# First values' bias moved into layer two's query bias, values evacuated by ScalarE, and the start of a cross-attention kernel laid out anew

## Chip, cores and metric

The kernel runs on the 8 cores of one Trainium2 chip, each with two of the sixteen sequences; the cores exchange nothing. The metric is the device time of the slowest core in microseconds, the median of several executions.

## The reference, cut to what matters

```python
def _mha(xq, xk, xv, Wq, bq, Wk, bk, Wv, bv, Wo, bo, causal):
    q = einsum('bsd,hde->bhse', xq, Wq) + bq      # 16 heads of 16 elements
    k = einsum('bsd,hde->bhse', xk, Wk) + bk
    v = einsum('bsd,hde->bhse', xv, Wv) + bv
    scores = einsum('bhqe,bhke->bhqk', q, k) * scale
    ...                                            # causal mask in the first layer
    w = softmax(scores)
    out = einsum('bhqk,bhke->bhqe', w, v)
    return out.transpose(...).reshape(...) @ Wo + bo

n = layernorm(x)
h = _mha(n, n, n, Wq1, bq1, Wk1, bk1, Wv1, bv1, Wo1, bo1, causal=True)
x = x + _mha(h, ctx, ctx, Wq2, bq2, Wk2, bk2, Wv2, bv2, Wo2, bo2, causal=False)
# then x = x + FFN of 8 experts, weighted by the two best gate scores, of layernorm(x)
```

x and the context are (16, 256, 256) in float32. The rows of a softmax sum to one, so a bias on the values passes through the first attention unchanged, as a constant row.

## The kernel before, in words

Every factor of a product is split in a high part (a rounded float32r copy, made by ScalarE) and a low part (the difference, made by VectorE or GpSimd); a product of 256 by 256 is then twelve TensorE instructions, of high by high, high by low and low by high. `weight_high` and `weight_low` split the weights in the order of `WEIGHTS`; two weights share one load of 512 KB (`load_weights`), into places that come free only when the two before in them are split. `POOL_SPLITS` lists the weights whose low part is GpSimd's.

The order of all engines is written out by hand in **ticks**. Each engine's block loops over the ticks and does what belongs to it, in program order, and waits for semaphores where it must; a tick has no length of its own. `S_START` and `T_START` place the 64 scores and the 64 shifted, transposed scores, eight to a half of the heads; `VALUES_AT` the products of probabilities with values; `JOBS_AT` all other TensorE products. A job's result is evacuated by ScalarE and VectorE in the same tick, or, if it is in `LATE`, in the next. `SPLITS_AT` says when ScalarE makes a high part (the low part follows a tick later, `LOWS_LATER`), `LOADS_AT` when the sync queue loads a pair of weights. Negative ticks are the start. Three PSUM banks go round among the jobs (`banks_of_jobs`), so a job also waits for the evacuation of the job three before it.

Layer one: `xt` transposes the normalised x, `k1`, `q1`, `v1` are its keys, queries (two halves each, so `("k1", 1)` is the second half of sequence 0's keys) and values. `fill_keys` and `first_queries` or `fill_queries` move them by DMA into stacked tiles; `fill_keys` first waits for `minus_set`, two fills of the key tile by GpSimd. A score of layer one is followed by two VectorE instructions (`row_max`), `mt` transposes the maxima of eight heads, `maxima` puts them into the stack by DMA, and from then on the shifted scores can run and ScalarE's `exponent` after them; GpSimd masks the diagonal blocks. `exponent(0)` writes into `prob`, whose first parts hold the raw context, so it waits for `ctx_split`, which GpSimd raises once for each sequence, and for `foldb`.

The **fold**: the output product of layer one and the query product of layer two are one, WQO = Wo1 Wq2 (job `fold`), and the output bias goes through it into layer two's query bias (job `foldb`, added into `bias`, from which four small DMAs make `q_bias[:, 1]` at tick `FOLDED_BIAS`). `k2`, `v2`, `q2` are layer two's keys, values and queries.

`v1` is evacuated by VectorE, at line 765, which adds the bias row:

```python
ins = nc.vector.tensor_tensor(val[q][:, t, :, 0:HD],
                              g[:, t, :].rearrange("p (h e) -> p h e", h=H),
                              rows[:, row, :].rearrange("p (h e) -> p h e", h=H), ALU.add)
```

`keep_warm` runs products of zeros on TensorE, `WARM_UP` of them at the start and the counts of `WARM_AFTER` behind the tick named. GpSimd's `split_gate` splits the gate weights and the second FFN bias at tick `GATE_SPLIT`; it waits for their loads.

Of the kernel before, what the change touches and what calls it, by code (L numbers as in the profile page):

```python
# [76 lines left out]
S_START = (0, 9, 17, 25, 43, 53, 63, 71)  # L77
T_START = (13, 22, 30, 41, 58, 66, 75, 84)
BOTH_HALVES = (0, 1)
WARM_UP = 20  # L80
WARM_AFTER = {-19: 6, 3: 1, 4: 1, 5: 1, 6: 1, 7: 1, 8: 1}
# [93 lines left out]
def build(nc, x, ctxT, watt, w12, wg, bcol, brow, b2, const, out):  # L175
    ctx = ExitStack()
    with ctx:
# [970 lines left out]
```

## Time and profile before

| | us |
|---|---|
| median of 3 runs (164.27 to 166.46) | 164.32 |
| the profiled execution, its own time | 163.76 |
| its slowest core's span, first to last instruction | 162.0 |
| spans of the 8 cores | 158.8 to 162.0 |
| TensorE busy | 148.4 (92%) |
| VectorE busy | 104.9 (65%) |
| ScalarE busy | 93.6 (58%) |
| GpSimd busy | 73.2 (45%) |

The profile shows one execution, on its slowest core (core 4), and times run from that core's first instruction. The execution's own time holds 1.7 us around the span. PE is TensorE, PEld its weight loads, DVE is VectorE, ACT ScalarE, POOL GpSimd, SP the sync engine; a q behind the name is the engine's queue, where DMAs are issued. A busy share is a mean over stages of different kinds; the stages are what to read.

### The profile page before, as it was taken

What the parts mean: (1) busy time and instruction counts of PE and PEld (TensorE: products, weight loads), DVE (VectorE), ACT (ScalarE), POOL (GpSimd) and SP (SyncE); (2) the same over time, 40 slices, a digit from 0 to 9 for tenths busy, and PEclk for the clock granted to TensorE, in tenths of its full rate; (3) what the DMA queues carried; (4) which work ended last, traced back from release to release, by engine and by line L of the source; (5) the groups of instructions that cost most, each with busy time, mean ns of one, the idle gap of its engine ahead of it and who ended that gap; (6) DMA issues with size and microseconds to landing.
All of it is one profiled execution on the core that took longest, in us unless ns stands there. A gap on an engine that the chain in (4) does not pass through costs nothing.

```text
span 162.0 us, 3395 instructions; the slowest of 8 cores (158.8 to 162.0 us)
## 1 busy us (share of the span) xinstructions
PE 148.4 (92%) x1220; PEld 128.7 (79%) x1220; DVE 104.9 (65%) x324; ACT 93.6 (58%) x186; POOL 73.2 (45%) x89
## 2 busy tenths in 40 slices
PE   6969869849979999999999999999999999999991
PEld 5759659838758788768868775889999999999990
DVE  5477549948899936998698756315766737542442
ACT  7444433555866978646697668694433544646330
POOL 8778823597896975606000001036333433633500
PEclk9999999995999999999999999999999999999999
DMA  3895979952243635751410000000000000200001
GB/s 100 194 270 161 282 169 298 308 198 49 89 151 116 196 130 192 259 155 52 164 36 0 2 6 2 0 0 4 0 0 4 2 0 0 69 0 0 0 4 65
DMA packets 15324, 15.10 MB, mean 93 GB/s; under 512 B 1771, under 2 KB 14411, under 8 KB 15307
## 3 DMA queue, kind: packets, MB, share of 16 engines
q1 hardware_dynamic: 14795, 14.03, 29.4%
q10 hardware_dynamic: 512, 0.85, 1.6%
q8 instruction: 10, 0.16, 0.5%
q14 instruction: 7, 0.06, 0.1%
HBM read 7.98 MB, written 0.52 MB: 52 GB/s over the span
## 4 chain that ended last, share of the span: by engine, by line
PE 69%; DMA 11%; DVE 7%; SPq 4%; ACT 3%; issue 2%; ACTq 0%; DVEq 0%
PE g_bank L878 22%; PE s_bank L878 11%; PE t_bank L1055 9%; PE s_bank L1042 8%; PE o_bank L1076 8%; DMA prob<-in_ctxT 4%; DMA prob<-in_watt 4%; PE g_bank L886 4%; DMA sums<-in_w 3%; SPq L365 3%; DVE mx L702 2%; PE g_bank L997 2%; SPq L389 1%; PE g_bank L1003 1%; DVE w_down L672 1%
## 5 line engine op out<-in xcount | busy, mean ns | idle before, releaser
L544 ACT ACTIVATE prob<-t_bank 128x384 f32<-128x384 f32 (+1 forms) x64 | 32.8, 543 | 11.0 <-PE t_bank L1055 9.4
L1042 PE MATMUL s_bank<-stack_k,stack_q 128*128 128x256 f32 x128 | 29.6, 317 | 5.1 <-DVE mx L709 3.1
L1042 PEld LDWEIGHTS s_bank<-stack_k,stack_q 128*128 128x128 f32 x128 | 20.2, 195 | 10.8 <-DVE mx L709 3.7
L1055 PE MATMUL t_bank<-stack_q,stack_k 128*128 128x256 f32 x128 | 26.6, 299 | 0.4 <-DMA stack_q<-mrow 0.3
L518 POOL TENSOR_TENSOR staging_q<-raw_own,staging_q 128x512 fp32r<-128x512 f32 x10 | 12.9, 1293 | 23.1 <-ACT staging_q L618 22.9
L702 DVE TENSOR_REDUCE mx<-s_bank 128x2 f32<-128x512 f32 x32 | 20.7, 685 | 2.7 <-PE s_bank L1042 2.5
L1055 PEld LDWEIGHTS t_bank<-stack_q,stack_k 128*128 128x128 f32 x128 | 20.0, 197 | 2.6 <-ACT prob L544 1.6
L878 PE MATMUL g_bank<-act_t,w_up 128*128 128x256 f32 x132 | 17.7, 285 | 0.0
L878 PEld LDWEIGHTS g_bank<-act_t,w_up 128*128 128x128 f32 x132 | 16.5, 191 | 0.7 <-issue 0.4
L513 POOL TENSOR_SCALAR_AFFINE_SELECT prob<-prob 128x256 f32<-128x256 f32 x32 | 13.7, 444 | 4.6 <-ACT prob L544 4.3
L1076 PE MATMUL o_bank<-prob,val 128*32 128x256 f32 (+1 forms) x256 | 15.4, 358 | 0.0
L709 DVE CUSTOM_DVE_ANT_0 s_bank<-s_bank,cst 128x256 f32<-128x256 f32 x32 | 14.8, 463 | 0.0
L442 POOL TENSOR_TENSOR rstd<-rstd,power 128x2 f32<-128x2 f32 x4 | 2.8, 699 | 25.9 <-DVE rstd L684 25.9
L793 DVE SCALAR_TENSOR_TENSOR sums<-g_bank,wexp,sums 128x256 f32<-128x256 f32 x20 | 8.7, 479 | 8.2 <-PE g_bank L878 8.0
L868 PE MATMUL o_bank<-staging_q 128*128 128x512 f32 x32 | 10.9, 479 | 1.4 <-POOL staging_q L446 1.4
L886 PE MATMUL g_bank<-act_t,w_att 128*128 128x256 f32 x72 | 10.1, 285 | 2.0 <-DVE act_t L731 2.0
L878 PE MATMUL g_bank<-w_down,staging_q 128*128 128x256 f32 x84 | 11.4, 285 | 0.0
L886 PEld LDWEIGHTS g_bank<-act_t,w_att 128*128 128x128 f32 x72 | 9.1, 190 | 2.8 <-DVE w_att L672 1.7
L518 POOL TENSOR_TENSOR o_t<-x_in,o_t 128x512 fp32r<-128x512 f32 x5 | 6.4, 1290 | 10.4 <-ACT o_t L618 10.4
L613 ACT ACTIVATE raw_own<-g_bank,bias 128x256 f32<-128x256 f32 x14 | 5.9, 471 | 8.5 <-PE g_bank L878 7.1
L706 DVE CUSTOM_DVE_ANT_0 s_bank<-s_bank,cst 128x128 f32<-128x128 f32 x32 | 9.6, 301 | 1.5 <-PE s_bank L1042 1.1
L878 PEld LDWEIGHTS g_bank<-w_down,staging_q 128*128 128x128 f32 x84 | 10.6, 192 | 0.0
(152 smaller groups left out, 285.4 us busy)
## 6 DMA issues: line engine op xcount, KB each, us to landing
stack_k<-w_down SPq DMA_DIRECT2D x24, 128.0 KB, 2.7
sums<-in_w SPq DMA_DIRECT2D x4, 512.0 KB, 4.5
raw_own<-in_w SPq DMA_DIRECT2D x4, 512.0 KB, 4.0
prob<-in_watt SPq DMA_DIRECT2D x3, 512.0 KB, 6.5
stack_q<-staging_q SPq DMA_DIRECT2D x12, 128.0 KB, 2.1
stack_q<-staging_q ACTq DMA_DIRECT2D x3, 256.0 KB, 4.4
stack_q<-staging_q SPq DMA_DIRECT2D x3, 256.0 KB, 3.4
x_in<-in_x SPq DMA_DIRECT2D x2, 256.0 KB, 4.3
```

Of the source, the lines that this page charges most:

```text
L513: nc.gpsimd.affine_select(out=diagonal, in_=diagonal, compare_op=ALU.is_ge, fill=0.0, base=0, pattern=[[0, 2], [1, P]], channel_multiplier ...
L518: nc.gpsimd.tensor_tensor(hid[number % HIDDEN][:, LO], relu[number % HIDDEN][:], hid[number % HIDDEN][:, HI], ALU.subtract).then_inc(hid_l ...
L544: nc.scalar.activation(prob[:, h % HALF, low:], t_bank[n % 2][:, low:], ACT.Exp, scale=HD ** -0.5) \
L702: nc.vector.tensor_reduce(mx[q][:, :, col:col + 1], s[:, :].rearrange("p (c k) -> p c k", c=2), AX.X, ALU.max).then_inc(max_done, 1)
L706: nc.vector.tensor_tensor_reduce(out=s[:, 0:P], in0=s[:, 0:P], in1=cst[:, CAUSAL + P:CAUSAL + 2 * P], scale=1.0, scalar=-3e38, op0=ALU.add ...
L709: nc.vector.tensor_tensor_reduce(out=s[:, S:2 * S], in0=s[:, S:2 * S], in1=cst[:, CAUSAL:CAUSAL + 2 * P], scale=1.0, scalar=-3e38, op0=ALU ...
L868: nc.tensor.matmul(o_bank[:], zeros[:, 0:P], zeros, start=True, stop=True)
L878: last = nc.tensor.matmul(g[:, o * D:(o + 1) * D], still[:, a, c, o * P:(o + 1) * P], moving[:, b, c, :], start=(c == 0 and a == b), stop= ...
L886: last = nc.tensor.matmul(g[:, 0:S], weights[:, a, c, o * P:(o + 1) * P], data[:, b, c, :], start=(c == 0 and a == b), stop=(c == C2 - 1 a ...
L1042: return nc.tensor.matmul(s_bank[g % 2][:, c * S:(c + 1) * S], stack_q[q][:, at(h), c * P:(c + 1) * P], stack_k[q][:, at(h), h % 2, :], st ...
L1055: return nc.tensor.matmul(t_bank[n % 2][:, col:col + S], stack_k[u % B][:, at(h), h % 2, c * P:(c + 1) * P], stack_q[u % B][:, at(h), :], ...
L1076: last = nc.tensor.matmul(o_bank[32 * i:32 * i + 32, lo:base + S], val[q][:, c, h, :], src, start=(c == 0), stop=(c == 1), skip_group_chec ...
```

## The change

The bias of the first values is no longer added to the values. Instead a new job, `biasv`, multiplies it with both parts of the folded weight WQO at tick 27, and VectorE adds the two columns to `q_bias[:, 1]`. With that, `v1` is a plain copy, which ScalarE now makes. The bias comes as a column by a small DMA (`v_bias`); `rows` no longer loads its first row.

The first pair of weights has the key weights first; key and query weights are loaded by a DMA each, with a semaphore each, and only the key weights are split before the ticks. The loads of rows, context, second weights, gate and fold are placed at ticks -7 to -3, the first expert's load at -1, and many jobs, splits and warm-ups at other ticks. `fold` moves from tick -3 to 7, `foldb` to 9, the split of the gate to -5.

```diff
-S_START = (0, 9, 17, 25, 43, 53, 63, 71)
-T_START = (13, 22, 30, 41, 58, 66, 75, 84)
+S_START = (0, 8, 17, 25, 43, 53, 63, 71)
+T_START = (13, 22, 30, 41, 57, 66, 75, 84)
-WARM_UP = 20
-WARM_AFTER = {-19: 6, 3: 1, 4: 1, 5: 1, 6: 1, 7: 1, 8: 1}
+WARM_UP = 14
+WARM_AFTER = {-19: 8, -5: 2, -4: 1, -3: 1, -2: 2, -1: 1, 2: 2, 3: 2, 4: 1, 8: 2, 13: 1, 16: 1, 19: 2}
 JOBS_AT = {
-    -19: [("xt", 0)], -5: [("k1", 0)], -4: [("k1", 1)],
-    -3: [("q1", 0), ("q1", 1), ("xt", 1), ("foldb", 0), ("fold", 0)], -1: [("k1", 2), ("k1", 3)],
-    1: [("v1", 0)], 3: [("q1", 2)], 4: [("q1", 3)], 6: [("v1", 1)],
-    9: [("mt", 0)], 10: [("k2", 0)], 11: [("k2", 1)], 17: [("mt", 1)], 25: [("mt", 2)], 27: [("hd", 0)],
+    -19: [("xt", 0)], -6: [("k1", 0)], -5: [("k1", 1)], -4: [("q1", 0)], -3: [("q1", 1), ("xt", 1)], -1: [("k1", 2)],
+    0: [("k1", 3)], 1: [("v1", 0)], 3: [("q1", 2)], 4: [("q1", 3)], 6: [("v1", 1)], 7: [("fold", 0)], 8: [("mt", 0)],
+    9: [("foldb", 0)], 10: [("k2", 0)], 11: [("k2", 1)], 17: [("mt", 1)], 25: [("mt", 2)], 27: [("biasv", 0), ("hd", 0)],
...
-WEIGHTS = [("att", n) for n in (WQ1, WK1, WV1, WK2, WV2, WO2)] + [(m, e) for e in range(E) for m in ("up", "down")]
+WEIGHTS = [("att", n) for n in (WK1, WQ1, WV1, WK2, WV2, WO2)] + [(m, e) for e in range(E) for m in ("up", "down")]
-EARLY_SPLITS = 2
-POOL_SPLITS = {3, 5, 6, 7, 8, 9, 10, 13, 15, 17, 18, 19}
+EARLY_SPLITS = 1
+POOL_SPLITS = {3, 4, 5, 6, 7, 8, 9, 10, 13, 14, 16, 17, 18, 19}
 SPLITS_AT = {
-    -3: [2], 2: [3], 8: [4, 5], 9: [6], 12: [7], 15: [8], 18: [9], 20: [10], 21: [11], 27: [12], 29: [13], 32: [14],
+    -19: [1], -3: [2], -1: [3], 4: [4, 5, 6, 7], 13: [8], 18: [9], 20: [10], 21: [11], 27: [12], 29: [13], 30: [14],
...
-LOADS_AT = {5: [3], 12: [4], 17: [5], 21: [6], 25: [7], 35: [8], 38: [9], 54: [10]}
+LOADS_AT = {-1: [3], 5: [4], 9: [5], 26: [6], 28: [7], 35: [8], 38: [9], 55: [10]}
-LN1_STATS, LN1_NORM = -5, -3
-CTX_SPLIT = (3, 7)
-CTX_LOAD, GATE_SPLIT, B2_REST = -2, 10, 13
-FOLDED_BIAS = 15
+LN1_STATS, LN1_NORM = -9, -4
+CTX_SPLIT = (1, 5)
+ROWS_LOAD, FOLD_LOAD = -7, -3
+CTX_LOAD, GATE_SPLIT, B2_REST = -4, -5, 6
+FOLDED_BIAS = 9
...
             load_x(0)
-            load_weights(0)
+            sp.dma_start(raw_pair(0)[:, WK1], watt[WK1].rearrange("(c p) n -> p c n", p=P)).then_inc(w_in[0], DMA_INC)
             sp.dma_start(cst[:, 0:P], const[:, 0:P]).then_inc(ident_in, DMA_INC)
             sp.dma_start(bias[:], bcol).then_inc(bias_in, DMA_INC)
+            sp.dma_start(raw_pair(0)[:, WQ1], watt[WQ1].rearrange("(c p) n -> p c n", p=P)).then_inc(queries_in, DMA_INC)
...
-            sp.dma_start(rows[:], brow.partition_broadcast(P)).then_inc(rows_in, DMA_INC)
-            load_fold()
...
+                if ROWS_LOAD == tick:
+                    sp.dma_start(rows[:, 1:3], brow[1:3].partition_broadcast(P)).then_inc(rows_in, DMA_INC)
+                if FOLD_LOAD == tick:
+                    load_fold()
+                    sp.dma_start(v_bias[:], brow[0].rearrange("(c p) -> p c", p=P),
+                                 allow_slow_non_contiguous=True).then_inc(v_bias_in, DMA_INC)
...
+                elif name == "v1":
+                    act.wait_ge(val_set[number], 1)
+                    nc.scalar.activation(val[number][:, :, :, 0:HD], g.rearrange("p t (h e) -> p t h e", h=H),
+                                         ACT.Copy).then_inc(read[name], 1)
...
                         if name == "q2" and number == 0:
-                            act.wait_ge(read["foldb"], 1)
+                            act.wait_ge(read["biasv"], 1)
...
+                elif name == "biasv":
+                    dve.wait_ge(q_bias_in, (1 + PAIRS) * DMA_INC)
+                    nc.vector.tensor_tensor(q_bias[:, 1, :], psum[:, 0:2], q_bias[:, 1, :], ALU.add) \
+                        .then_inc(read[name], 1)
...
+                elif name == "biasv":
+                    pe.wait_ge(read["fold"], 1)
+                    pe.wait_ge(v_bias_in, DMA_INC)
+                    for o in range(C2):
+                        for c in range(C2):
+                            for part in (HI, LO):
+                                folded = w_att[:, ATT_PLACE[WQO], part, c, o * P:(o + 1) * P].bitcast(F32)
+                                last = nc.tensor.matmul(g[:, o:o + 1], folded, v_bias[:, c:c + 1],
+                                                        start=(c == 0 and part == HI),
+                                                        stop=(c == C2 - 1 and part == LO))
```

## Rows read from the trace of the kernel before

**Rows 1.** The page's costliest groups: count, busy us, mean ns, idle before them.

```profile
L709 DVE CUSTOM_DVE_ANT_0 s_bank<-s_bank,cst 128x256 f32<-128x256 f32 x32 | 14.8, 463 | 0.0
L706 DVE CUSTOM_DVE_ANT_0 s_bank<-s_bank,cst 128x128 f32<-128x128 f32 x32 | 9.6, 301 | 1.5 <-PE s_bank L1042 1.1
```

**Rows 2.** Stages: length, busy time per engine, granted clock, DMA share, GB/s.

```profile
21.70:30.00 8.30, 7.95 (x58) 7.51 (x59) 7.45 (x37) 3.41 (x8) 2.58 (x2) 1.00 0.93 262
...
37.50:48.00 10.50, 9.28 (x76) 7.53 (x76) 9.22 (x45) 7.44 (x16) 8.71 (x16) 0.87 0.32 103
48.00:64.00 16.00, 15.83 (x161) 13.05 (x161) 12.01 (x47) 12.98 (x30) 11.76 (x20) 1.00 0.48 156
```

**Rows 3.** The chain of waits in order of time: start us, us, what.

```profile
13.82 0.62 SPq L365
...
18.68 7.28 DMA prob<-in_ctxT
```

**Rows 4.** Timeline of the start: start us, us, engine, line, what, idle before.

```profile
3.69 0.75 DVE L677 BATCH_NORM_STATS2 stats<-x_in 128x6 f32<-128x256 f32 x2 [0.62 <-DMA x_in<-in_x]
...
7.87 1.15 ACT L531 ACTIVATE w_att<-prob 128x512 fp32r<-128x512 f32 x1 [2.07 <-DMA prob<-in_watt]
...
9.45 1.80 POOL L451 MEMSET stack_k<- 64x2048 f32 x1
10.09 0.71 DVE L672 TENSOR_TENSOR w_att<-prob,w_att 128x512 fp32r<-128x512 f32 x1
...
11.29 0.77 DVE L677 BATCH_NORM_STATS2 stats<-x_in 128x6 f32<-128x256 f32 x2
...
11.55 3.11 PE L886 MATMUL g_bank<-act_t,w_att 128*128 128x256 f32 x24 [1.31 <-DVE act_t L731]
...
13.45 0.88 DVE L689 SCALAR_TENSOR_TENSOR res<-x_in,mv,rstd 128x256 f32<-128x256 f32 x2
...
15.25 2.09 ACTq L563 DMA_DIRECT2D stack_q<-staging_q  x3
...
20.38 0.51 SPq L348 DMA_DIRECT2D wg_raw<-in_wg  x1
...
21.75 0.75 PE L1042 MATMUL s_bank<-stack_k,stack_q 128*128 128x256 f32 x4 [1.25 <-DMA stack_k<-w_down]
```

**Rows 5.** DMA issues, the gate's load: count, KB, us from issue to landing.

```profile
wg_raw<-in_wg SPq DMA_DIRECT2D x1, 8.0 KB, 7.8
```

**Rows 6.** Timeline of GpSimd ahead of the first exponent.

```profile
30.05 1.28 POOL L499 TENSOR_TENSOR act_t<-prob,act_t 128x512 fp32r<-128x512 f32 x1 [2.07 <-ACT act_t L662]
...
33.33 0.20 POOL L462 CAST wg_flat<-wg_raw 128x16 fp32r<-128x16 f32 x1
...
34.24 0.72 POOL L468 TENSOR_TENSOR heads<-heads,b_stack 24x256 f32<-24x256 f32 x1
```

**Rows 7.** Timeline around the first exponent.

```profile
34.30 0.63 ACT L533 ACTIVATE w_up<-sums 128x512 fp32r<-128x512 f32 x1 [2.67 <-DMA sums<-in_w]
...
35.93 0.47 DVE L709 CUSTOM_DVE_ANT_0 s_bank<-s_bank,cst 128x256 f32<-128x256 f32 x1
...
36.07 0.49 ACT L544 ACTIVATE prob<-t_bank 128x384 f32<-128x384 f32 x1
...
36.51 0.51 PE L1042 MATMUL s_bank<-stack_k,stack_q 128*128 128x256 f32 x2 [1.98 <-DVE mx L709]
```

**Rows 8.** Timeline: a values' evacuation (VectorE), a PSUM copy (ScalarE).

```profile
18.15 0.60 ACT L588 ACTIVATE w_att<-g_bank 128x512 fp32r<-128x512 f32 x1 [0.17 <-PE g_bank L948]
...
24.91 0.75 DVE L765 TENSOR_TENSOR val<-g_bank,rows 128x256 f32<-128x256 f32 x2
```

**Rows 9.** Timeline: the products of the bias column and of the fold.

```profile
15.27 1.01 PE L955 MATMUL g_bank<-bias,prob 128*128 128x1 f32 x8
...
16.14 1.97 PE L948 MATMUL g_bank<-prob 128*128 128x256 f32 x8
```

**Rows 10.** One microsecond of the table of stages, columns as in rows 2.

```profile
38.00:39.00 1.00, 1.00 (x7) 1.00 (x6) 0.74 (x6) 0.25 (x1) 0.41 (x1) 0.50 0.04 1
```

More of the change, by code:

```diff
@@ L107 @@
 VALUES_AT = {
-    21: [0], 24: [1], 29: [2], 30: [3], 35: [4], 42: [5], 48: [6], 52: [7], 62: [8], 68: [9], 73: [10], 74: [11],
-    83: [12], 85: [13], 88: [14], 92: [15],
+    21: [0], 23: [1], 29: [2], 30: [3], 38: [4], 42: [5], 48: [6], 51: [7], 62: [8], 68: [9], 73: [10], 74: [11],
+    82: [12], 85: [13], 89: [14], 92: [15],
 }
-WEIGHTS = [("att", n) for n in (WQ1, WK1, WV1, WK2, WV2, WO2)] + [(m, e) for e in range(E) for m in ("up", "down")]
+WEIGHTS = [("att", n) for n in (WK1, WQ1, WV1, WK2, WV2, WO2)] + [(m, e) for e in range(E) for m in ("up", "down")]
 ATT_PAIRS = 3
-EARLY_SPLITS = 2
-POOL_SPLITS = {3, 5, 6, 7, 8, 9, 10, 13, 15, 17, 18, 19}
+EARLY_SPLITS = 1
+POOL_SPLITS = {3, 4, 5, 6, 7, 8, 9, 10, 13, 14, 16, 17, 18, 19}
 LOWS_LATER = 1
 SPLITS_AT = {
-    -3: [2], 2: [3], 8: [4, 5], 9: [6], 12: [7], 15: [8], 18: [9], 20: [10], 21: [11], 27: [12], 29: [13], 32: [14],
-    34: [15], 38: [16, 17], 54: [18], 56: [19], 59: [20], 67: [21],
-}
-LOADS_AT = {5: [3], 12: [4], 17: [5], 21: [6], 25: [7], 35: [8], 38: [9], 54: [10]}
-LN1_STATS, LN1_NORM = -5, -3
-CTX_SPLIT = (3, 7)
-CTX_LOAD, GATE_SPLIT, B2_REST = -2, 10, 13
-FOLDED_BIAS = 15
-KEYS_FILL = (35, 56)
-RESIDUAL = (25, 30)
-LN2_VAR, LN2_NORM = (84, 96), (85, 97)
+    -19: [1], -3: [2], -1: [3], 4: [4, 5, 6, 7], 13: [8], 18: [9], 20: [10], 21: [11], 27: [12], 29: [13], 30: [14],
+    31: [15], 36: [16], 38: [17], 57: [18], 58: [19], 59: [20], 67: [21],
+}
+LOADS_AT = {-1: [3], 5: [4], 9: [5], 26: [6], 28: [7], 35: [8], 38: [9], 55: [10]}
[4 more added lines that the diff above has]
+FOLDED_BIAS = 9
+KEYS_FILL = (33, 54)
+RESIDUAL = (25, 31)
+LN2_VAR, LN2_NORM = (86, 94), (86, 95)
 LATE = {
[3 rows of a table removed]
+    ("bw", 0), ("bw", 1), ("fold", 0), ("foldb", 0), ("hd", 4), ("hd", 6), ("k1", 0), ("k1", 1), ("k1", 3), ("k2", 0),
+    ("k2", 1), ("k2", 3), ("ot", 2), ("ot", 6), ("ot", 7), ("q1", 0), ("q1", 2), ("q2", 0), ("v1", 0), ("v1", 1),
+    ("v2", 1), ("w2", 9), ("w2", 13),
 }
@@ L304, in raw_place @@
         def raw_place(n):
-            return raw_pair(n // 2)[:, n % 2]
+            kind, i = WEIGHTS[n]
+            return raw_pair(n // 2)[:, i % 2 if kind == "att" else n % 2]
         def natural(w):
@@ L523, in weight_high @@
             def weight_high(n):
-                act.wait_ge(w_in[n // 2], DMA_INC)
+                if WEIGHTS[n] == ("att", WQ1):
+                    act.wait_ge(queries_in, DMA_INC)
+                else:
+                    act.wait_ge(w_in[n // 2], DMA_INC)
                 for later, name, count in ((WK2, "k1", 2 * B), (WV2, "v1", B), (WO2, "q1", 2 * B)):
@@ L577, in evacuate @@
                 g = psum[:, :].rearrange("p (c s) -> p c s", c=2)
-                if name not in ("xt", "ht", "q1", "k1", "q2", "k2", "ot", "w1", "mt", "gate", "fold"):
+                if name not in ("xt", "ht", "q1", "k1", "q2", "k2", "ot", "w1", "mt", "gate", "fold", "v1"):
                     return
@@ L715, in evacuate @@
                 g = psum[:, :].rearrange("p (c s) -> p c s", c=2)
-                if name in ("mt", "gate"):
+                if name in ("mt", "gate", "v1"):
                     return
@@ L756, in evacuate @@
                                             ALU.subtract).then_inc(read[name], 1)
-                elif name in ("v1", "v2"):
-                    q, row = number, 0 if name == "v1" else 1
-                    if name == "v1":
-                        dve.wait_ge(val_set[q], 1)
-                        dve.wait_ge(rows_in, DMA_INC)
-                    else:
-                        dve.wait_ge(av_done, 4 * q + 4)
+                elif name == "v2":
+                    q, row = number, 1
+                    dve.wait_ge(rows_in, DMA_INC)
+                    dve.wait_ge(av_done, 4 * q + 4)
                     for t in range(2):
```

4 lines of the change are left out of this document (3 added, 1 removed), and 14 rows, old and new, of tables (JOBS_AT, LATE).

## Prediction

> **What bounds the kernel now.** I read the table of stages first [rows 2]. From 48 us on TensorE is the limit: 15.83 busy of 16.00 us between 48 and 64, so whatever is added to its queue there is paid. Ahead of that it is not: 9.28 of 10.50 us from 37.5 to 48, where VectorE is as full (9.22); and between 21.7 and 30, the first scores, VectorE has 7.45 of 8.30. A row maximum of layer one is two instructions, 301 and 463 ns on average [rows 1], some 0.76 us, so eight of them alone are 6.1 us of that stage.
>
> The chain of waits shows what the early part hangs on: the issues of six key transfers, the first at 13.82 for 0.62 us, and behind them the context load, 7.28 us from 18.68 on [rows 3]. The timeline gives the steps [rows 4]: ScalarE waits 2.07 us for the first load, of two weights, until 7.87 and needs 1.15 us for the query weights (permuted) before the key weights; the keys' product starts at 11.55; the queries leave from 15.25; the first score runs at 21.75.
>
> Then comes the knot [rows 7]. ScalarE stands 2.67 us at the first expert weight, whose load was queued late, until 34.30. Behind it wait the two key evacuations of layer two and the first exponent, which starts at 36.07; TensorE waits 1.98 us for row maxima at 36.51. After this first exponent little waits, so its start, and how many scores are done by then, set the end. So I work out three things: that start, the lead in scores, and what is added later.
>
> **The start.** The key weights are loaded alone. Between the landing of x (3.69, when VectorE takes it up) and that of both weights (7.87 at the latest, [rows 4]) I put half the bytes at half the time: 5.8. An estimate, bounds 4.7 and 7.85 (as late as the pair). ScalarE is free at about 5.8; an unpermuted high part is 0.6 and a low part 0.71 [rows 4, 8], so the weights are ready at 7.4, and x, normalised at 6.7, transposed, copied and split, at 8.65. The warm-up products ahead of the transposes, fourteen instead of twenty, I count as over by then. The keys' product starts at some 8.75 instead of 11.55.
>
> Of these 2.8 us not all go on. The key transfers also wait for GpSimd's second fill of the key tile, which ends at 9.45 + 1.80 = 11.25 [rows 4] and is not moved; four transfers of high parts go then, some 0.65 us apart. The last two need the low part of the second half of keys, and ahead of it VectorE has the low part of the query weights (to 10.5: landing about 8.1, ScalarE 1.15, VectorE as long), the statistics and normalisation of the second sequence (3.04 us now from 11.29 to 14.33, a key low part included [rows 4]) and that low part: about 14.0. The transfers end at 15.3, where the six now end before 18.68, and the context load is issued 3.4 us earlier. The first score waits for queries that leave ScalarE's queue from about 13.6 (15.25 now) and for keys; I put it at 19.6, bounds 18.6 and 21.0.
>
> **The scores.** Taking the bias of the first values away moves two evacuations from VectorE, 0.75 us each, to ScalarE, 0.60 us each for the same PSUM area [rows 8]. VectorE gets 1.5 us back in a stage that it limits. ScalarE pays by its order: it must now, at tick 4, make the high parts of both value and output weights, and the first of these waits for the second values' product at tick 6, about 26.2. Behind it stand three more high parts, the second context half, the evacuation of these values, the fold and the first maxima: eight pieces of about 0.6 us, 4.8 us. The maxima leave at 31.0, or 31.6 if the expert weight lands late, and the first shifted product is possible at 33.4 to 34.0 (34.02 now). The fold, 1.97 us on TensorE [rows 9], moves out of idle time into tick 7; it covers itself with the wait for the eighth row maximum and the ScalarE queue above. If fold weights land after 26.4, TensorE stands there, but it would stand later anyway.
>
> **GpSimd's queue** is what I expect to be last. The first exponent writes over the context, so it waits for both low parts of it. Now GpSimd's second ends at 30.05 + 1.28 = 31.33 [rows 6]. In the changed order GpSimd goes first to the gate weights (tick -5), which now it handles at 33.33, when they have long landed; then the key weights of layer two, the first context part, four weights (one of them was VectorE's, 0.71 there) and only then the second context part: seven splits at 1.28, 9.0 us, behind 1.65 us of gate and output-bias work (33.33 to 34.96 [rows 6]). The gate lands 7.8 us after its issue [rows 5], which at 20.38 [rows 4] is 1.7 us behind the context's: 9.5 us after 15.3 is 24.8; counted from when the key traffic is through it is up to 25.8. I take 25.1. Sum: 25.1 + 1.65 + 9.0 = 35.8, **0.3 us earlier** than 36.07. Bounds: 33.8 and 37.0. The Trainium skill ("DMA: Bandwidth & Descriptors", Queues, rings and completion order) says that one issuing engine has one ring on each DMA engine, whose descriptors are consumed in order, so the small gate load stands behind a megabyte. The trace agrees, with 7.8 us for 8 KB. By that rule GpSimd waits as I have it; without it, an 8 KB load would be there by 19 and the exponent would hang on the shifted product alone, 34.0 to 34.5.
>
> **The lead.** At 36.07 now, eleven row maxima are through, the twelfth is running (from 35.93, [rows 7]) and one key low part is still to come. In the new order TensorE and VectorE go on while the exponent waits: after the ninth maximum and the fold's low part (about 31.9), four more and both key low parts take 4.1 us, to about 36.0. So 13 are done: two maxima and a low part of about 0.5, 2.0 us. I take **-1.8 us**, bounds -0.5 and -3.0 (all sixteen done). This lead holds up to tick 25, since VectorE paces these ticks [rows 2]. A later exponent enlarges it, an earlier one eats it, so the two terms partly cancel.
>
> **What is added.** The new bias product is eight plain fp32 products of one column. The four of the other bias column show as eight passes in 1.01 us [rows 9], so these are 16 passes, 2.0 us, at tick 27, in the stage where TensorE is full [rows 2], with the normalisation of heads behind it in VectorE's queue. ScalarE works off two exponents and a split meanwhile. I take **+1.6 us**, bounds +0.9 and +2.5. It waits for nothing: its row of 1 KB is loaded 30 us before.
>
> The four warm-ups within ticks 13 to 19 lie in TensorE's idle time, 0.2 us each if not. The small bias transfers moved to tick 9 of the sync queue stand ahead of a weight load that must wait for GpSimd's split of the same buffer anyway. The other moved jobs (ticks 33 to 95) I cost at **-0.1**, bounds -0.6 and +0.5: TensorE's idle time in [rows 2] bounds the gain.
>
> **How the numbers follow.** -0.3 - 1.8 + 1.6 - 0.1 = -0.6. The profiled execution took 163.76 us, 1.72 more than its slowest core's span of 162.04; it becomes 163.2. The median of the runs, 164.32, stands 0.56 above it: **163.7**, chance 0.45.
>
> **Rivals.**
> - *The gate lands early.* Other cores are quicker to their loads; if the gate lands by 23.5, the exponent starts with the shifted product at about 34.3, -1.8, the lead shrinks to 1.2: -1.8 - 1.2 + 1.6 - 0.1 = -1.5, 162.8; with a first score at 18.6 as well, 162.0. I write 162.4. For it: nothing else holds the queue. Against it: two 512 KB loads in front. 0.25.
> - *The new product hides as well.* With an early exponent, a lead of 2, the product at its lower end and the other jobs at -0.4: -1.8 - 2.0 + 0.9 - 0.4 = -3.3, 161.0. 0.12.
> - *Slower: the score stage at the low clock.* TensorE's granted clock stood at 0.50, the 1.2 of 2.4 GHz, between 38 and 39 us [rows 10], after the wait that ends at 36.51. The new start has fewer products between 12 and 19 us than now. If it falls there, scores, values, fold and the rest up to the maxima (about 9 us of products) take up to twice as long for a time; with 6 us at the low clock they lose 3, the shifted product starts at 36.8, the exponent at 37.2, and no more than 0.5 of lead is left: +1.1 - 0.5 + 1.6 - 0.1 = +2.1, 166.4. It decides once the maxima leave after 33.6. The Trainium skill ("TensorE: Matmul & The Clock Gate", Part 1) has the throttled clock as the state that activity lifts; the row agrees on this core. 0.10.
> - *The change does not bring the start forward.* If the half load lands no earlier than the pair, context and gate stay where they are (28.2), and the long GpSimd queue puts the exponent at 38.9: +2.8, lead at its bound of 3.0, +1.6 - 0.1: +1.3, 165.6. 0.08.
>
> Two per cent of 164.32, 3.3 us, is about what a measurement of this kernel can tell from no change. Below 161.0 lie half of the second rival and the edges of two cases, 0.13; above 167.6 the edges of the slow ones, 0.05; 0.82 between. The range of 160.9 to 166.3 leaves out about as much at its lower end as at its upper.
>
> **What would show it.** Right: keys' product at 8 to 9 us, first score at 19 to 20.5, GpSimd idle to about 25 and then without a gap until the first exponent at 35 to 36.5, which waits for it; the row maxima two ahead at that time; sixteen short passes at tick 27 with the other engines behind. Wrong: an exponent released by the shifted product, a half clock before 30 us, or a bias product with no gap behind it.

## The result, and the profile after

| | before | after |
|---|---|---|
| median of 20 runs each, side by side (us) | 164.68 (163.69 to 166.46) | 166.56 (165.92 to 167.11) |
| profiled execution | 163.76 | 166.62 |
| slowest core's span in it | 162.0 | 164.8 |

The ratio is 1.012, 95% interval 1.0104 to 1.0135: **slower by 1.2%**, where 0.4% faster was forecast, and just above the range. The profiled execution of before lies 0.9 under the median of its runs, so the two profiles differ by 2.86 us, the medians by 1.88.

The main yardstick below is the start of ScalarE's exponents (row n of line 556 on a core). On core 4, the slowest in both profiles:

| exponent | 0 | 11 | 15 | 31 | end of span |
|---|---|---|---|---|---|
| before | 36.07 | 48.24 | 51.30 | 67.91 | 162.0 |
| after | 39.33 | 50.17 | 54.63 | 71.63 | 164.8 |

So the first exponent comes 3.26 later, 1.33 of that is won back up to exponent 11, 1.40 is lost between 11 and 15 (the bias product), and 0.53 is won from there to the end: +2.80. Only the first number lies outside the bounds that the prediction gave its terms.

But the 1.33 is not all lead in scores. In before the granted clock of core 4 stood at 0.50 from 36.9 to 40.3 us ([rows 10] shows one microsecond of it); in after it stood at 1.00 there (below, 37.50 to 48.00). The four cores of before whose clock stayed up take 11.40 us from exponent 0 to 11, the four whose clock fell 12.02 to 12.24, and all eight of after 10.83 to 10.93. By this comparison some 0.56 us on core 4 is lead, and some 0.77 a low clock that before had and after has not.

The table of stages of after, columns as in [rows 2], with the start cut finer:

```profile
16.00:18.00 2.00, 0.21 (x1) 0.24 (x2) 1.05 (x2) 1.12 (x2) 1.94 (x3) 0.95 0.97 292
18.00:20.00 2.00, 1.81 (x7) 1.31 (x7) 0.24 (x1) 0.00 (x0) 1.63 (x2) 0.50 0.90 232
20.00:22.00 2.00, 0.90 (x4) 0.93 (x5) 0.48 (x1) 0.47 (x1) 0.00 (x0) 0.50 0.93 249
22.00:24.00 2.00, 2.00 (x11) 2.00 (x10) 1.13 (x7) 0.76 (x2) 0.00 (x0) 0.50 0.94 259
24.00:26.00 2.00, 2.00 (x15) 1.96 (x14) 0.95 (x4) 0.63 (x2) 0.20 (x1) 0.84 0.99 250
...
21.70:30.00 8.30, 8.30 (x56) 8.08 (x56) 5.30 (x26) 3.07 (x6) 3.99 (x6) 0.82 0.98 262
37.50:48.00 10.50, 8.95 (x80) 6.96 (x80) 8.35 (x43) 7.10 (x17) 7.00 (x12) 1.00 0.26 72
48.00:64.00 16.00, 14.52 (x144) 12.23 (x142) 11.98 (x52) 11.11 (x26) 12.22 (x22) 1.00 0.50 141
```

TensorE did 0.21 us in the two from 16 to 18, and from then on its granted clock stood at 0.50, the 1.2 of 2.4 GHz, until 24.6. Every core had such a stretch: it began between 16.3 and 19.6 us and lasted 6.8 us, on core 3 10.2. In before every core kept 1.00 from 10 to 34 us. With the clock at half, TensorE became the full engine of the score stage (8.30 of 8.30), and VectorE, which had 7.45 of 8.30 in [rows 2], fell to 5.30: taking 1.5 us off VectorE there helped nobody (e13 below puts it back, and the first exponent is no later than in e4).

The steps on TensorE (start, us):

```profile
9.86 1.59 PE L903 MATMUL g_bank<-act_t,w_att 128*128 128x256 f32 x12
...
30.76 1.89 PE L965 MATMUL g_bank<-prob 128*128 128x256 f32 x8
...
32.72 0.38 PE L1049 MATMUL g_bank<-cst,mx 128*8 128x128 f32 x2
...
34.03 1.05 PE L972 MATMUL g_bank<-bias,prob 128*128 128x1 f32 x8 [0.23 <-ACT val L601]
...
38.79 0.50 PE L1082 MATMUL t_bank<-stack_q,stack_k 128*128 128x256 f32 x2 [1.01 <-DMA stack_q<-mrow]
...
51.31 1.84 PE L981 MATMUL g_bank<-v_bias,w_att 128*128 128x1 f32 x16
```

They are the keys' product, the fold, the transpose of the first maxima, the fold's bias product, the first shifted products and the new bias product. The fold and its bias, in idle time in [rows 9], now stand on either side of the maxima. The chain of waits (start, us, what) shows what the first exponent hung on:

```profile
15.60 5.37 DMA stack_q<-staging_q
20.97 0.14 issue
21.10 0.77 PE s_bank L1069 x2
...
31.32 0.61 ACT w_att L545
31.93 0.52 ACT w_up L545
32.45 0.52 ACT w_down L545
32.97 0.53 ACT act_t L678
33.50 0.48 ACT val L601
33.98 0.48 ACT w_att L604
34.46 0.26 ACT mrow L614
34.72 0.02 issue
34.74 4.00 DMA stack_q<-mrow
38.75 0.04 issue
38.79 0.52 PE t_bank L1082 x2
39.31 0.02 issue
39.33 0.49 ACT prob L556
```

The maxima, transposed at 32.72, stand in ScalarE's queue behind six other pieces (the output weights' split, the first expert's two, context, values, fold) until 34.36, and their 8 KB take 4.00 us from issue to the first shifted product, which in before ran at 34.02. TensorE had other work for most of that time and stood idle for the last 1.01 us of it. GpSimd, which the prediction had last, is not in the chain:

```profile
25.80 0.20 POOL L471 CAST wg_flat<-wg_raw 128x16 fp32r<-128x16 f32 x1 [6.18 <-DMA wg_raw<-in_wg]
...
31.49 2.54 POOL L515 TENSOR_TENSOR w_att<-raw_own,w_att 128x512 fp32r<-128x512 f32 x2 [1.53 <-ACT w_att L545]
...
36.45 1.31 POOL L508 TENSOR_TENSOR act_t<-prob,act_t 128x512 fp32r<-128x512 f32 x1
```

Its last context part ends at 37.76, 1.0 us ahead of the shifted product, and it had stood idle 1.53 us before, waiting for ScalarE.

### The profile page after: what moved, and what is told of

Same layout as the page of the kernel before. It is cut to its first block, busy times and chain, and to the rows that moved or that the text cites. A ratio compares the mean times of both kernels' runs of the same rounds, so it can differ in the third digit from the quotient of the medians.

```text
span 164.8 us, 3446 instructions; the slowest of 8 cores (163.1 to 164.8 us)
## 1 busy us (share of the span) xinstructions
PE 151.6 (92%) x1244; PEld 132.1 (80%) x1244; DVE 103.3 (63%) x319; ACT 94.6 (57%) x188; POOL 75.3 (46%) x91
## 4 chain that ended last, share of the span: by engine, by line
PE 79%; DMA 6%; DVE 5%; ACT 5%; issue 2%; ACTq 1%; POOL 0%; DVEq 0%; POOLq 0%
PE g_bank L895 23%; PE s_bank L895 11%; PE s_bank L1069 9%; PE o_bank L1103 8%; PE t_bank L1082 8%; PE o_bank L885 6%; PE g_bank L903 6%; DMA stack_q<-staging_q 3%; DMA stack_q<-mrow 2%; ACT prob L556 2%; PE g_bank L1024 2%; DVE mx L718 2%; PE g_bank L1030 1%; PE g_bank L981 1%; DVE w_down L688 1%
## 5 line engine op out<-in xcount | busy, mean ns | idle before, releaser
L1082 PEld LDWEIGHTS t_bank<-stack_q,stack_k 128*128 128x128 f32 x128 | 19.2, 189 | 4.0 <-ACT prob L556 2.2
L885 PE MATMUL o_bank<-staging_q 128*128 128x512 f32 x40 | 14.8, 493 | 1.4 <-POOL staging_q L455 1.4
L903 PE MATMUL g_bank<-act_t,w_att 128*128 128x256 f32 x72 | 11.7, 306 | 2.0 <-DVE act_t L747 2.0
L903 PEld LDWEIGHTS g_bank<-act_t,w_att 128*128 128x128 f32 x72 | 10.4, 211 | 2.8 <-issue 2.6
L885 PEld LDWEIGHTS o_bank<-staging_q 128*128 128x128 f32 x40 | 9.0, 241 | 2.9 <-POOL staging_q L455 1.4
```

The source lines that it names most:

```text
L885: nc.tensor.matmul(o_bank[:], zeros[:, 0:P], zeros, start=True, stop=True)
L903: last = nc.tensor.matmul(g[:, 0:S], weights[:, a, c, o * P:(o + 1) * P], data[:, b, c, :], start=(c == 0 and a == b), stop=(c == C2 - 1 a ...
L1082: return nc.tensor.matmul(t_bank[n % 2][:, col:col + S], stack_k[u % B][:, at(h), h % 2, c * P:(c + 1) * P], stack_q[u % B][:, at(h), :], ...
```

## Experiments

Theories: **clock** (the low clock in the score stage), **queue** (ScalarE's order and the maxima's transfer), **placement** (fold and bias product stand where TensorE is full) and, from the prediction, **GpSimd's queue**. Ratios are to the kernel before, run on the same chip; what an edit is worth in time is the difference of two ratios times 164.6 us. The exponents and the end are medians of the eight cores of each profile.

| kernel | time | ratio (95%) | exp 0 | exp 3 | exp 11 | exp 15 | end |
|---|---|---|---|---|---|---|---|
| before | | 1 | 34.48 | 37.58 | 45.99 | 49.04 | 159.8 |
| after | 166.56 | 1.0120 (1.0104 to 1.0135) | 38.32 | 40.30 | 49.16 | 53.62 | 164.3 |
| e1_warm | 166.05 | 1.0112 (1.0072 to 1.0151) | 36.72 | 39.02 | 47.86 | 52.32 | 162.9 |
| e6_experts_late | 165.67 | 1.0078 (1.0054 to 1.0102) | 36.61 | 39.34 | 48.19 | 52.65 | 163.1 |
| e8_warm_experts | 164.27 | 0.9997 (0.9980 to 1.0014) | 34.77 | 37.68 | 46.54 | 51.00 | 161.4 |
| e2_order | 170.39 | 1.0358 (1.0319 to 1.0397) | 36.74 | 42.89 | 52.46 | 56.93 | 167.1 |
| e3_load | 170.75 | 1.0394 (1.0354 to 1.0434) | 37.81 | 40.17 | 52.68 | 57.15 | 167.5 |
| e4_nobias | 164.83 | 1.0023 (0.9995 to 1.0052) | 38.34 | 40.33 | 49.19 | 52.24 | 162.4 |
| e7_early_bias | 166.05 | 1.0100 (1.0077 to 1.0124) | 39.35 | 41.33 | 50.18 | 53.23 | 163.7 |
| e9_all | 163.38 | 0.9942 (0.9920 to 0.9964) | 36.63 | 38.62 | 47.48 | 50.53 | 161.1 |
| e13_v1_dve | 165.41 | 1.0053 (1.0021 to 1.0086) | 38.09 | 40.07 | 48.58 | 51.63 | 162.4 |
| e10_fold_early | 165.18 | 1.0050 (1.0024 to 1.0077) | 36.21 | 38.32 | 47.39 | 51.85 | 162.2 |
| e11_fold_experts | 164.55 | 1.0004 (0.9976 to 1.0031) | 33.57 | 37.16 | 46.23 | 50.69 | 160.9 |
| e12_fold_exp_bias | 163.42 | 0.9931 (0.9906 to 0.9957) | 34.46 | 38.56 | 47.59 | 50.65 | 160.1 |
| e14_gate_late | 166.44 | 1.0112 (1.0084 to 1.0140) | 38.23 | 40.29 | 49.14 | 53.59 | 163.8 |
| e15_gate_combined | 164.20 | 0.9973 (0.9945 to 1.0001) | 34.00 | 37.63 | 47.41 | 51.07 | 161.4 |
| e16_split_combined | 162.61 | 0.9875 (0.9846 to 0.9904) | 34.69 | 37.79 | 46.82 | 49.87 | 159.4 |
| e17_gate_split_comb | 164.60 | 1.0006 (0.9984 to 1.0029) | 34.23 | 37.34 | 47.65 | 51.42 | 161.1 |
| e18_bias24 | 162.49 | 0.9879 (0.9849 to 0.9909) | 33.91 | 36.80 | 46.37 | 49.42 | 159.8 |
| e19_warm | 163.18 | 0.9922 (0.9896 to 0.9948) | 34.76 | 37.87 | 46.90 | 49.96 | 159.7 |

**Clock alone.**

```diff
-WARM_AFTER = {... -2: 2, -1: 1, 2: 2, ...}
+WARM_AFTER = {... -2: 8, -1: 6, 2: 2, ...}
```

> The changed kernel with six more filling products after the second image's transposes and five more after the third keys' product; nothing else. Theory 'clock' (the score stage ran at the 0.50 level because TensorE had too little to do from 15.8 to 21.1 us): the granted clock stays at 0.9 or more from 16 to 26 us, the first maxima's transpose comes about 1.9 us earlier than its 32.72, the first exponent 1.5 to 2 us earlier than 39.33, the time about 1.5 us shorter (165.0). Theory 'queues' (ScalarE's order and the collision of the maxima's transfer hold the first exponent, the clock is covered): the clock rises but the first exponent stays within 0.5 us of 39.33 and the time within 0.5 us of the changed kernel's.

The clock stays up (core 3, its slowest):

```profile
18.00:20.00 2.00, 1.80 (x10) 1.23 (x9) 0.00 (x0) 0.44 (x1) 1.29 (x2) 1.00 0.75 221
...
22.00:24.00 2.00, 2.00 (x17) 1.91 (x17) 1.57 (x10) 0.96 (x3) 0.00 (x0) 1.00 1.00 278
```

The first exponent comes 1.6 us earlier, as expected of the clock. Of the time nothing certain is left: the ratio's interval holds that of after; over their runs the median core gains 0.74 us (164.02 to 163.28), the slowest 0.45. What comes last on core 3 is another wait, the first expert's load, issued at 21.14 into a busy DMA stretch:

```profile
21.14 10.01 DMA sums<-in_w
```

It lands at 31.14, and ScalarE's splits of it stand ahead of the maxima. Behind this the clock fell again, from 35.8 to 39.2 us on core 3 and from 34.4 to 37.8 on core 1, the two cores with the longest spans. In all six executions of e1 the slowest core is one whose mean clock is 0.99 or less. There are 14 such core spans of 48, with a median of 164.2 us; the other 34 have 162.8, where all cores of after have 164.0. So e1 keeps the clock up where it fell in after, but not on every core up to the exponents, and the time, which is the slowest core's, hides most of what it gives.

**Queue alone, and both.**

```diff
-    ... 4: [4, 5, 6, 7], 13: [8], ...
+    ... 4: [4, 5], 9: [6, 7], 13: [8], ...
```

> The changed kernel with only the splits of the first expert's two weights moved, from loop step 4 to step 9 (ScalarE: behind the first maxima; GpSimd: behind the second context part). The attention weights' splits stay, so the next load isn't held back as in the run before it that moved four. Theory 'queues': with 1.0 us of splits gone from ScalarE ahead of the maxima and their transfer issued before the 512 KB load (34.10), the first exponent comes at 36 to 37 instead of 39.33 on core 4, GpSimd's second context part ends at about 35.3 instead of 37.76, and the time falls by 1.5 to 2.5 us. Theory 'clock': the transposes of the maxima stay at 32.7 and the time falls by under 0.7 us. A rival for both: the expert's halves come late on GpSimd, hold the first masks, and the gain is lost by the eighth exponent.

> The two edits of e1_warm and e6_experts_late together. In e1_warm the first exponent was held by the first expert's load (landed 31.14 on core 3) that ScalarE's splits wait for, so neither edit alone shows its worth. Theory 'clock and queue are two waits one behind the other': first exponent at 34.5 to 35.5 in the median of the cores (38.32 in the changed kernel, 36.72 in e1_warm), time 2.5 to 3.5 us under the changed kernel's. If one of them is the whole cause: no better than the better of the two alone.

e6 gives 1.7 us at the first exponent and 0.7 in time, with the clock still low. Both edits together give 3.55 at the first exponent, about the sum of 1.6 and 1.7, and 2.0 in time, more than the sum of 0.1 and 0.7. So these are two waits, one behind the other, and with both gone the kernel is as fast as before; only one of 96 core spans of e8 has a mean clock of 0.99 or less. On core 4 of e8 no TensorE row from 28 to 35 us has any idle time ahead of it:

```profile
28.04 1.89 PE L965 MATMUL g_bank<-prob 128*128 128x256 f32 x8
...
30.00 0.38 PE L1049 MATMUL g_bank<-cst,mx 128*8 128x128 f32 x2
...
30.92 0.95 PE L972 MATMUL g_bank<-bias,prob 128*128 128x1 f32 x8
```

The third wait is TensorE itself, with the fold and its bias product in its queue (1.89 and 0.95 us, which overlap the rows beside them a little).

**Two wrong tries at the queue.**

e2:

```diff
-    ... 4: [4, 5, 6, 7], 13: [8], ...
+    ... 9: [4, 5, 6, 7], 13: [8], ...
```

e3:

```diff
-    ... 4: [4, 5, 6, 7], 13: [8], 18: [9], ...
+    ... 4: [4, 5, 6, 7], 16: [8], 18: [9], ...
-LOADS_AT = {-1: [3], 5: [4], 9: [5], ...
+LOADS_AT = {-1: [3], 9: [4, 5], ...
```

> The changed kernel with the splits of the second values' and outputs' weights and the first expert's two (four in all) moved from loop step 4 to step 9, behind the first maxima on ScalarE and behind both context parts on GpSimd; the load that waits for two of them falls behind the maxima's transfer with them. Theory 'queues': the maxima's copy follows its transpose by 0.1 us instead of 1.64, the transfer takes 1.5 to 2 us instead of 4.0, the first exponent comes 2.5 to 3.5 us earlier (36 to 37), the time 2 to 3 us shorter (163.5 to 164.5). Theory 'clock': the transpose of the maxima stays at 32.7, and what the copy gains is lost again at GpSimd or the splits that now come late: under 1 us.

> The changed kernel with one load of 512 KB moved from ahead of the maxima's transfer to behind it and the first split of its weights three loop steps later; ScalarE's and GpSimd's orders up to the first exponent stay. If the collision makes the transfer long: 4.0 us from issue to the first shifted product falls to 2 or less, the first exponent moves by 1.3 to 1.7 us and is then held by GpSimd's last context part (37.76), the time falls by 1 to 1.6 us. If the transfer is long for its own sake: no movement over 0.3 us.

The first exponent did come earlier, by 1.6 and 0.5, but both kernels are 2.4 and 2.7% slower than after by their ratios: with the load of the second expert put back, ScalarE stands at its split, between exponents 0 and 1 in e2 (core 4):

```profile
41.56 0.63 ACT L545 ACTIVATE w_up<-raw_own 128x512 fp32r<-128x512 f32 x1 [4.03 <-DMA raw_own<-in_w]
```

In e3 it is the same between exponents 3 and 4 (1.91 us on core 4). e3 settles the transfer only in part: issued at 34.44 with no load beside it, its product runs at 37.32, straight behind TensorE's other work, so it took at most 2.88 instead of 4.00.

**The bias product: left out, moved, and undone.**

In e4 and e13 `("biasv", 0)` leaves step 27; e13 evacuates v1 by VectorE as the code before does, with all three bias rows loaded. e7:

```diff
-    ... 27: [("biasv", 0), ("hd", 0)],
+    ... 12: [("biasv", 0)], ... 27: [("hd", 0)],
-FOLDED_BIAS = 9
+FOLDED_BIAS = 13
...
-nc.vector.tensor_tensor(q_bias[:, 1, :], psum[:, 0:2], q_bias[:, 1, :], ALU.add)
+nc.vector.tensor_tensor(bias[:, BQ2:BQ2 + 2], psum[:, 0:2], bias[:, BQ2:BQ2 + 2], ALU.add)
```

e9 is e7 with the edits of e1 and e6.

> The changed kernel without the product of the folded weights with the values' bias: the first values' bias is left out of the result. Everything else stays. If that product costs what the trace shows at its place (1.84 us of TensorE, 1.4 us more between exponents 11 and 15 than before): the time falls by 1.2 to 1.6 us. If the stretch is bound by VectorE or ScalarE, which catch up: under 0.5 us.

> The changed kernel with the product of the folded weights and the values' bias moved from loop step 27 to step 12, where TensorE waits for the first shifted product, and added into the bias before the four small transfers that spread it. If the product's cost is its place (TensorE full between exponents 11 and 15): 1.2 to 1.7 us shorter, as in the run that leaves it out. If it only moves the cost to the first exponent: no change within 0.4 us.

> The edits of e1_warm, e6_experts_late and e7_early_bias together. If the three costs add: 4 to 5 us under the changed kernel's time, 161.5 to 162.5, about 1.5 per cent faster than the kernel before. If the bias product only fills idle time that the other two edits remove, 1 us less of it.

> The other part of the change undone: the first values are evacuated by VectorE with their bias added there, as before, and the folded product is gone; order, loads and places are the changed kernel's. In e4_nobias the product alone was worth 1.7 us. If VectorE has room in the score stage (5.30 busy of 8.30 us): the time is e4_nobias's, 164.5 to 165.2, and the move of the bias cost 1.5 us net. If VectorE's additions (four of about 0.4 us) delay the row maxima and the scores with them: 1 us over e4_nobias, and the move is about even.

In e7 and e9 the product is added with its columns in another order than the queries' bias has, and e4 leaves the values' bias out, so these three stand for their time and not for the result. Without the product, exponents 11 to 15 take 3.05 us instead of 4.46, and the time falls by 1.6: it costs what the trace shows. At step 12 the same 1.4 us come back, but the first exponent pays 1.0 (e7) or, once TensorE is full there, 1.9 (e9 against e8). With bias and evacuation on VectorE again (e13), the time is 1.1 us under after, with the intervals apart, and 0.5 over e4, with intervals that overlap: in this layout the move of the bias by itself is a loss of about 1.1 us.

**Fold back in its old place.**

e10:

```diff
-    ... -3: [("q1", 1), ("xt", 1)], ... 7: [("fold", 0)], ... 9: [("foldb", 0)],
+    ... -3: [("q1", 1), ("xt", 1), ("foldb", 0), ("fold", 0)],
-ROWS_LOAD, FOLD_LOAD = -7, -3
+ROWS_LOAD, FOLD_LOAD = -7, -19
```

e11 adds the edit of e6 to it, and e12 to that:

```diff
-    ... -1: [("k1", 2)], ... 27: [("biasv", 0), ("hd", 0)],
+    ... -1: [("k1", 2), ("biasv", 0)], ... 27: [("hd", 0)],
...
+nc.vector.tensor_copy(bias_sum[:], psum[:, 0:2])
...
+nc.vector.tensor_tensor(q_bias[:, 1, :], bias_sum[:], q_bias[:, 1, :], ALU.add)
```

> One part of the change undone: fold and its bias product go back to where the kernel before had them (loop step -3, behind the second image's transposes), and their 512 KB load to the start; all else is the changed kernel. In e8_warm_experts TensorE had no idle time left from 27.8 to 35 us, and 2.5 us of it were fold (1.54) and its bias product (0.95), which before ran at 15.27 to 18.1 where TensorE waits anyway. Theory 'placement' (these products left idle time, where they also kept the clock, for a stretch that TensorE bounds): clock at 0.9 or more from 16 to 26 us without any filling product, first transpose of the maxima at about 29.5 instead of 32.72, first exponent 2 to 3 us earlier than the changed kernel's (median of cores 38.32), time 1 to 2 us shorter; ScalarE's queue then holds the rest. Rival: the early load (512 KB) delays the stacks' transfers by as much, the first score comes 2 us later and nothing is won.

> e10_fold_early with the first expert's splits behind the first maxima as in e6_experts_late. Theory 'placement' and 'queue' together: first exponent at 32.5 to 34 in the median of cores (before 34.48, e8_warm_experts 34.77), time 162 to 163.5, faster than before by about 1 per cent. If GpSimd's queue (gate split at its head, then the context parts and the splits) is what comes last then, as the prediction had it: first exponent at 33.5 to 34.5, released by GpSimd.

> e11_fold_experts with the product of folded weights and values' bias moved to loop step -1, where TensorE waits for the first stacks, its result kept in a tile of its own and added to the queries' bias by VectorE at step 27. In e7 and e9 the product at step 12 gave 1.4 us between exponents 11 and 15 but cost 1.0 to 1.9 ahead of the first exponent, where TensorE was full. If it is free in idle time: 1.2 to 1.5 us under e11_fold_experts, 161 to 162, and clearly faster than before. If waiting for the folded weights' halves holds TensorE's queue there: the first score comes later and the gain is under 0.5.

e10 keeps the clock at 1.00 on all eight cores from 10 to 34 us without one added filler, brings the first exponent 2.1 us forward and the time down by 1.2: the idle time that the moved products left was behind the low clock, and putting them back cures it as the fillers of e1 do. Its rival is refuted (first score at 20.41 on core 4, 21.10 in after). In its chain, on core 4, the maxima's transfer again is long, issued beside the second expert's load:

```profile
31.98 3.77 DMA stack_q<-mrow
```

e11 starts its exponents 0.9 us before the kernel before does, yet takes 3.6 us for the first three (before: 3.1, after: 2.0), pays 1.4 more than before between exponents 11 and 15, and is no faster than before. In e12 the bias product in idle time gives its 1.4 us back and costs 0.9 at the first exponent; 0.7% faster than before. Its chain on core 2 names what now comes last:

```profile
18.73 8.16 DMA wg_raw<-in_wg
...
28.57 1.25 POOL w_att L516
29.83 1.25 POOL act_t L509
31.08 2.52 POOL w_att L516 x2
...
33.66 3.53 DMA raw_own<-in_w
...
37.21 0.63 ACT w_up L546
37.84 0.39 ACT prob L557
```

That is GpSimd's queue behind the gate, as predicted, but through a load and a split on ScalarE, and at the second exponent.

**The gate and that split.**

e14 (on after) and e15 (on e12):

```diff
-CTX_LOAD, GATE_SPLIT, B2_REST = -4, -5, 6
+CTX_LOAD, GATE_SPLIT, B2_REST = -4, 11, 13
```

e16 (on e12); e17 is e12 with both:

```diff
-    ... 9: [6, 7], 13: [8], ...
+    ... 9: [6, 7], 16: [8], ...
```

> The changed kernel with GpSimd's split of the gate's weights (and the small transfer behind it) moved from loop step -5, ahead of all its weight splits, to step 11, behind the second context part and the four splits. If GpSimd's queue behind the gate sets the first exponent, as the prediction had it (35.8): the first exponent comes up to 2.6 us earlier (the gate's wait and 1.65 us of its own). If it doesn't: in the changed kernel GpSimd waits 1.53 us for ScalarE at 31.49 in any case, so the first exponent and the time stay within 0.4 us.

> e12_fold_exp_bias with the same move of the gate's split. There the chain of waits ran over it: gate's transfer, gate's split, context part, two splits, load, ScalarE's next split at 37.2, second exponent. If that is the last wait: the load is issued 1.5 to 2 us earlier, the exponents 0 to 3 take 2.5 us instead of 4.1, and the time falls by 1 to 1.7 us (161.8 to 162.4). If another wait stands right behind it: under 0.5 us.

> e12_fold_exp_bias with ScalarE's first split of that load moved from loop step 13 (between exponents 0 and 1) to step 16 (behind exponent 3), the gate's split left at the head of GpSimd's queue. If ScalarE standing at a load that hasn't landed is what makes exponents 0 to 3 slow: they take 2.0 to 2.5 us, the time falls by about 1 us. If the masks on GpSimd, still behind, hold the first product with the values instead: the gain is gone by the eighth exponent.

> e12_fold_exp_bias with both moves. If they remove the same wait: the time of the better of the two, 161.8 to 162.5; if they add: 161 to 161.5, two per cent faster than the kernel before.

e14 moves nothing: in after GpSimd's wait for the gate was covered. In e16 one split moved by three steps (ScalarE's high part, with the low part a step behind it) makes exponents 0 to 3 take 3.1 us instead of 4.1 and the time 0.9875 of before. Moving the gate does harm, against my expectation: e15 is 0.7 us behind e12, with intervals that overlap, and e17 2.2 behind e16, with intervals apart. In e17 (core 1) the gate's work (37.14 to 39.10) then stands ahead of the first masks, and the weight splits that follow on GpSimd run beside VectorE's:

```profile
37.14 0.22 POOL L469 MEMSET wg_flat<- 128x152 f32 x1
...
44.48 1.29 POOL L516 TENSOR_TENSOR w_up<-sums,w_up 128x512 fp32r<-128x512 f32 x1
```

```profile
44.25 2.79 DVE L689 TENSOR_TENSOR w_down<-sums,w_down 128x512 fp32r<-128x512 f32 x1
```

VectorE's split stands in e17's chain of waits, between two row maxima. That it makes up the whole of the 2.2 us is not shown.

**The low clock that is left in e16.**

e18 (on e11, with the split of e16):

```diff
-    ... 27: [("biasv", 0), ("hd", 0)],
+    24: [("biasv", 0)], ... 27: [("hd", 0)],
```

e19 (on e16):

```diff
-WARM_AFTER = {... -2: 2, -1: 1, 2: 2, ...}
+WARM_AFTER = {... -2: 2, -1: 4, 2: 2, ...}
```

> e16_split_combined with the bias product at loop step 24, in the 1.0 us that TensorE there waits for VectorE, added to the queries' bias directly. If the one-column passes at 18.8 to 20.8 brought the low clock: it stays at 1.00 on all cores from 14 to 28 us, or falls earlier if TensorE is now idle in that place. The product fits the gap by 1.0 of its 1.84 us, so 0.8 us between exponents 8 and 12 come back: time 162 to 163.5, even with e16.

> e16_split_combined with three more filling products of 512 columns behind the bias product at loop step -1 (0.23 us each). If too few columns there brought the clock down: at 0.9 or more on all eight cores from 14 to 28 us, first exponents of all cores within 34 to 34.7, slowest core about 1 us earlier than in e16 (162.61), 161.4 to 162. If the clock falls for another reason: no change, or 0.4 us later by the fillers themselves.

In e16 four cores (0, 3, 4, 6) fell to 0.50 at about 22 us; here core 4:

```profile
18.84 1.92 PE L985 MATMUL g_bank<-v_bias,w_att 128*128 128x1 f32 x16
```

```profile
18.00:20.00 2.00, 1.94 (x18) 1.76 (x16) 1.29 (x2) 0.21 (x2) 1.26 (x2) 1.00 1.04 229
20.00:22.00 2.00, 2.00 (x16) 1.95 (x16) 1.15 (x5) 0.28 (x1) 0.00 (x0) 0.93 0.91 261
22.00:24.00 2.00, 2.00 (x11) 2.00 (x11) 1.37 (x7) 0.99 (x2) 0.00 (x0) 0.50 0.86 209
```

With the product at step 24 (e18), or with three fillers behind it (e19), seven of eight cores of the profile keep 1.00 there, core 4 not in either. In e18 core 4 is the core whose TensorE waits longest for the first score, 1.89 us up to 20.84 (0.91 to 1.56 on the others), and its clock falls at 21.3; in e19 core 4 has no such wait, and why it fell is open. But e18 is only even with e16 (162.49, 162.61), and e19 is behind it (163.18, with intervals that overlap a little), its first exponent no earlier. In all six executions of e16, and of e19, the slowest core is one whose mean clock is 0.99 or less (21 and 13 of 48 core spans; e18 has 5), so one such core is enough to set the time. Why e19, with fewer of them, is not ahead of e16 is not settled. e18 and e16 are the fastest: 1.2% under the kernel before, 2.4% under after by the ratios.

## Why the prediction was wrong

The profiled execution was to go from 163.76 to 163.2 (-0.6) and went to 166.62. By its own terms, on core 4: first exponent -0.3, measured **+3.26**; lead -1.8, measured -1.33, of which some 0.56 is lead; bias product +1.6, measured +1.40; the rest -0.1, measured -0.53. Two of its own signs of being wrong came: an exponent released by the shifted product, and a half clock before 30 us.

- *Start of the keys:* their weights were ready at 7.4 us, as worked out; x was split 1.0 us later than forecast, because the warm-up products, counted as over, ran until 7.7 ahead of its transposes, so the keys' product came at 9.86 instead of 8.75. The first score was put at 19.6, up to 21.0, and came at 21.10, released by the queries' last transfer (5.37 us, with the context and weight loads issued right behind it). The gain of 2.1 us became 0.65.
- *The step that failed* is the scores: the prediction ran them at full clock and had the maxima leave at 31.0 to 31.6 and the first shifted product at 33.4 to 34.0. They left at 34.4 and it ran at 38.8. ScalarE's eight pieces, put at 4.8 us from 26.2 on, took 3.9 but began at 30.8, when the second values' product was through; and from the maxima leaving to the shifted product it took 4.4 us instead of 2.4. The low clock makes 1.6 us of this at the first exponent (e1), ScalarE's queue and the transfer behind it another 1.7 to 2.0 (e6, e8 against e1).
- "The fold covers itself" was wrong: put back, it gives 2.1 us at the first exponent and 1.2 in time (e10). The wait meant to cover it, for VectorE's row maxima, was gone once TensorE was the full engine of the stage, and in the idle time that it left the clock fell.
- *GpSimd's queue last:* the gate landed at 25.75 (25.1 forecast), and the queue ran as drawn, but with 1.53 us of idle time in it and 1.0 us to spare; without the gate in it nothing changes (e14). Only when the waits ahead of it are gone does it come last (e12). The Trainium skill ("DMA: Bandwidth & Descriptors", Queues, rings and completion order) has the descriptors of one ring consumed in order; the trace agrees, with 6.6 us for the gate's 8 KB behind a megabyte. It decided nothing for the time.
- *Lead:* at the first exponent 14 row maxima were through on core 4 and 13 on the others, where 13 were forecast and before has eleven and a half. But these were worth some 0.56 us and not 1.8. That the stretch up to exponent 11 came within its bounds as nearly as it did is in part luck: the rest is the half clock of before at 38 us, which the prediction saw [rows 10] and did not take out of the lead.
- *Bias product:* right in size and in place; e4 has 1.6 us for it in time.
- *The rival of the low clock*, given 0.10, names the place (12 to 19 us) and nearly the time, 166.4. Its arithmetic does not hold: it put the exponent at 37.2, and the low clock of the score stage is 1.6 of the 3.84 us that the first exponent lost at the median of the cores. Undone alone (e1), it gives 0.1 us in time, which can't be told from nothing, with a low clock left elsewhere on the slowest cores. So its time comes near in part by luck. What its row of before showed at 38 us [rows 10], a half clock behind a wait, should have been weighed against the idle time that the moved fold would leave; 0.21 of 2.00 us busy is what came of it.

## What to carry to other kernels

Products that fill a wait do two things, their own work and keeping the clock; before moving them, count the idle time that they leave and the idle time of TensorE where they go. When several waits stand one behind the other, undoing one can show at its place (1.6 and 1.7 us at the first exponent) and hardly in time (0.1 and 0.7), while undoing both shows more than the sum (2.0); so look at each core, and undo in pairs, before a cause is called small. A load moved later has to take the split that waits for it along, and far enough (three steps were too few in e3), or the engine that splits stands in front of everything queued behind.

## What the runs showed of the hardware, unexpected

- TensorE busy without a gap in the records, 14 to 24 us, was no guarantee of the clock: in e16 half of the cores fell to 0.50 about 1 us behind sixteen one-column passes (rows above), and the other half, with the same passes, kept 1.00. In e18 core 4 fell in that place without these passes, behind a wait of 1.89 us. What decides is not shown.
- The 8 KB of maxima took 4.00 us with a 512 KB load issued on another queue 0.6 us ahead, 3.77 with one issued 0.1 us after it, and on core 2 of e12, where the load followed 2.3 us later, at most 2.25 (31.33 to 33.58). The load as the reason is likely; no run changed it alone.
- VectorE's split of one weight, 128 x 512, takes 0.68 us beside GpSimd's fills (6.72 us in after), 1.76 beside one of GpSimd's splits and a mask (46.87 in after) and 2.79 beside masks and a split (e17). The Trainium skill ("Trainium Architecture — The Big Picture", What this means for kernel authors) has the port pair that VectorE and GpSimd share as an exclusive lock; these rows are in keeping with that, and show a longer time, not whether VectorE waits or is slowed.
